# Four transformer layers on eight cores: self attention's stacks in two 64-row halves

**Profiler page.** How to read it: one execution, slowest core, us unless ns; L and a number is a source line. 1 busy time by engine, 2 the same in 40 slices (tenths; PEclk the granted TensorE clock), 3 DMA queues, 4 the chain that set the end, 5 groups by cost and what they waited for, 6 DMA issues and landing times.

```text
span 289.2 us, 8117 instructions; the slowest of 8 cores (286.7 to 289.2 us)
## 1 busy us (share of the span) xinstructions
PE 261.1 (90%) x2912; PEld 181.6 (63%) x2912; DVE 213.6 (74%) x867; ACT 199.3 (69%) x556; POOL 89.7 (31%) x140
## 2 busy tenths in 40 slices
PE   7789899999999999999988999866999999878775
PEld 3257575656757678786776776344779856634432
DVE  4959779978955346577999967999989989344341
ACT  5474846779899979979979864698563587506543
POOL 4100149410201544014547455747651000000100
PEclk9999979999999997999999879779999999999999
DMA  6999000000000000000000000000000000000000
GB/s 143 306 350 349 21 1 3 2 4 1 2 4 4 3 2 0 3 2 2 3 2 2 2 2 3 0 2 0 2 1 2 2 0 2 5 0 2 0 1 11
DMA packets 3032, 9.05 MB, mean 31 GB/s; under 512 B 739, under 2 KB 1968, under 8 KB 2608
## 3 DMA queue, kind: packets, MB, share of 16 engines
q1 hardware_dynamic: 2760, 8.48, 9.2%
q10 hardware_dynamic: 232, 0.05, 0.1%
HBM read 8.41 MB, written 0.07 MB: 29 GB/s over the span
## 4 chain that ended last, share of the span: by engine, by line
PE 61%; DVE 18%; ACT 12%; issue 6%; POOL 2%; DMA 1%; DVEq 0%; ACTq 0%
PE bank L1362 17%; PE outputs L1658 5%; PE bank L1378 4%; PE bank L1606 4%; PE bank L1475 4%; ACT PQ_others L1011 3%; PE outputs L1673 3%; PE bank L1500 3%; DVE mmax L1277 2%; ACT L894 2%; PE bank L1568 2%; PE bank L1414 2%; PE bank L1555 2%; ACT PT L912 2%; PE bank L1515 2%
## 5 line engine op out<-in xcount | busy, mean ns | idle before, releaser
L810 POOL TENSOR_TENSOR rstd<-veps,half_neg 128x1 f32<-128x1 f32 x27 | 15.2, 561 | 128.6 <-DVE veps L1079 128.5
L1277 DVE TENSOR_REDUCE mmax<-bank 128x1 f32<-128x512 f32 x64 | 40.6, 684 | 5.3 <-PE bank L1475 4.8
L910 ACT ACTIVATE PT<-bank 128x512 f32<-128x512 f32 x64 | 34.9, 602 | 9.1 <-PE bank L1606 8.7
L1011 ACT ACTIVATE PQ<-bank,shift 128x77 f32<-128x77 f32 (+2 forms) x96 | 28.7, 424 | 14.1 <-DVE shift L1284 11.9
L1011 ACT ACTIVATE PQ_others<-bank,shift 128x77 f32<-128x77 f32 (+1 forms) x144 | 33.3, 344 | 4.1 <-PE bank L1362 1.8
L1284 DVE TENSOR_REDUCE shift<-bank 128x4 f32<-128x308 f32 (+2 forms) x56 | 26.6, 514 | 8.1 <-PE bank L1515 4.9
L1169 DVE COPY PT<-bank 77x512 f32<-77x512 f32 (+2 forms) x32 | 21.4, 681 | 9.1 <-PE bank L1362 9.1
L1378 PE MATMUL bank<-spread_out 128*128 128x512 bf16 (+3 forms) x92 | 24.6, 357 | 2.8 <-ACT PQ_others L1011 2.0
L912 ACT ACTIVATE PT<-bank 77x512 f32<-77x512 f32 (+2 forms) x40 | 23.1, 606 | 4.3 <-PE bank L1362 3.5
L1362 PE MATMUL bank<-ident,PQ_others 128*77 128x128 f32 (+1 forms) x144 | 23.2, 302 | 2.7 <-ACT PQ_others L1011 2.6
L1606 PE MATMUL bank<-QS,KS 99*128 99x256 bf16 x128 | 20.5, 273 | 1.8 <-DVE ctxT L1335 1.3
(11 more groups left out here) (165 smaller groups left out, 596.5 us busy)
## 6 DMA issues: line engine op xcount, KB each, us to landing
W<-in_w SPq DMA_DIRECT2D x1, 1920.0 KB, 23.3
ada_then_heads<-in_ada SPq DMA_DIRECT2D x1, 1664.0 KB, 10.5
Wg<-in_raw SPq DMA_DIRECT2D x1, 1088.0 KB, 16.4
rows<-in_row SPq DMA_DIRECT2D x1, 896.0 KB, 13.7
context_then_hidden<-in_wc SPq DMA_DIRECT2D x1, 512.0 KB, 12.0
rope<-in_rope SPq DMA_DIRECT2D x1, 512.0 KB, 18.1
vrows<-in_vrow SPq DMA_DIRECT2D x1, 448.0 KB, 11.2
W<-in_w SPq DMA_DIRECT2D x1, 384.0 KB, 17.4
```

Source lines behind the costliest of these rows:

```text
L910: act.activation(to, frm, ACT.Exp, scale=SCALE).then_inc(ready_by_scalar.sem, 1)
L1011: ins = act.activation(unturned(b, n)[:, k], src[:, k], ACT.Exp, bias=shift[:, b, n % slots, i:i + 1], scale=1.0 if s == TOPK16 else -1.0)
L1277: dve.tensor_reduce(mmax[:, b, t, h:h + 1], src[:, :], AX, ALU.max).then_inc(empty, 1)
```

**Old kernel.**

| | before |
|---|---|
| time, median of 3 runs | 292.22 us |
| time of the profiled execution | 291.01 us |
| its span, slowest core | 289.2 us (cores 286.7 to 289.2) |
| TensorE busy | 261.1 us (90%) |
| TensorE weight loads | 181.6 us (63%) |
| VectorE busy | 213.6 us (74%) |
| ScalarE busy | 199.3 us (69%) |
| GpSimd busy | 89.7 us (31%) |
| mean granted TensorE clock of the slowest core | 0.965 |
| chain that ended last | PE 61%, DVE 18%, ACT 12%, issue 6% |

**Reference program.**

```python
# layer 0
qkv = modulate(_ln(x), shift_a, scale_a) @ W_qkv + b_qkv      # 16 heads of 8
attn_w = jax.nn.softmax(jnp.einsum('bhqd,bhkd->bhqk', q, k) * scale, axis=-1)
attn_out = jnp.einsum('bhqk,bhkd->bqhd', attn_w, v) @ W_proj + b_proj
x = x + gate_a[:, None] * attn_out
# layer 2
s = jnp.einsum('bqhd,bkhd->bhqk', q, k) * scale
s = jnp.where(mask, s, jnp.finfo(s.dtype).min)
a = jax.nn.softmax(s, axis=-1)
```

**Change tried.** The stacks now have eight slots of 8 rows per head, 64 rows: six products, a slot for the maxima and one empty. Even heads take rows 0 to 63, odd heads rows 64 to 127, so query stacks of layer 0 hold a pair without zeros, in half the tile. A layer 0 item is now four even or four odd heads; even and odd products are issued in turn. The rows of ones come with the key copy's bias. Each mT is stored by two DMAs. In layer 2 the query stacks keep zeros and products use all 128 rows. The tables of turns, banks and idle columns are new ones.

```diff
-SPREAD_SLOTS = 25
+STACK_SLOTS = 8
+PRODUCT_AT = (0, 1, 2, 3, 5, 6)
+MAXIMA_AT = 4
...
+def rows_of(odd):
+    return slice(odd * STACK_ROWS, (odd + 1) * STACK_ROWS)
...
 def item_range(s):
-    return [(g, kt, j) for g in range(G) for kt in range(T if s == SELF0 else 1) for j in range(HG // HI[s])]
+    if s == SELF0:
+        return [(2 * n + odd, kt, 0) for n in range(G // 2) for kt in range(T) for odd in range(2)]
+    return [(g, 0, j) for g in range(G) for j in range(HG // HI[s])]
...
-        spread_out = sb("spread_out", [P, H2, SPREAD_SLOTS, 2 * D], BF16)
+        spread_out = sb("spread_out", [P, H2, 2, 3, 2, STACK_SLOTS, D], BF16)
-        QS = sb("QS", [P, H, S], BF16)
+        QS = sb("QS", [P, H2, S], BF16)
...
# SyncE, maxima into the query stacks
-                    sp.dma_start(QS[QK_ROWS:ROWS, half * H2:(half + 1) * H2, b * SH:(b + 1) * SH], mT[:, b, half, :])\
-                      .then_inc(s_ms[b][half], 16)
+                    for odd in range(2):
+                        rows_ = slice(odd * 3 * PAIRS_A_BANK, (odd + 1) * 3 * PAIRS_A_BANK)
+                        sp.dma_start(four(QS, half, slice(b * SH, (b + 1) * SH))[maxima_rows(odd)], mT[rows_, b, half, :])\
+                          .then_inc(s_ms[b][half], 16)
...
# GpSimd
-            pool.memset(KS[QK_ROWS:ROWS, :, :].bitcast(F32), TWO_ONES).then_inc(s_ones, 1)
+            link(pool.memset(ones_rows_of_keys[:, :], 0.0))
+            for odd in range(2):
+                pool.memset(ones_rows_of_keys[maxima_rows(odd), :], 1.0).then_inc(s_ones, 1)
             def constants():
+                for i, part in ((1, 2), (0, 1), (0, 2)):
+                    set_spread(pool.tensor_copy, s_spread_rest, i, part)
...
# ScalarE
-                    act.copy(KS[0:QK_ROWS, x[2], :], src[0:QK_ROWS, :]).then_inc(empty, 1)
+                    act.activation(KS[:, x[2], :], src[:, :], ACT.Identity, bias=ones_rows_of_keys[:, :]).then_inc(empty, 1)
-                    for odd in range(2):
-                        ins = act.activation(QS[0:QK_ROWS, 2 * x[2] + odd, :], src[0:QK_ROWS, :], ACT.Identity,
-                                             scale=odd_rows[0:QK_ROWS, odd:odd + 1])
-                    ins.then_inc(empty, 1)
+                    act.copy(QS[:, x[2], :], src[:, :]).then_inc(empty, 1)
...
# VectorE, start
-            dve.memset(spread_all, 0.0).then_inc(s_zeros, 1)
+            dve.memset(spread_out[:, :, :, :, :, :, :].rearrange("p h i n o r d -> p (h i n o r d)"), 0.0).then_inc(s_zeros, 1)
...
# TensorE, a maximum's product
-                    ins = pe.matmul(to[:, :], QS[0:QK_ROWS, h, at:at + P], KS[0:QK_ROWS, h // 2, :],
+                    ins = pe.matmul(to[:, :], QS[rows_of(h % 2), h // 2, at:at + P], KS[rows_of(h % 2), h // 2, :],
                                     start=True, stop=True)
# TensorE, layer 0 scores
-                    for pair in range(HI[s] // 2):
-                        h = first + 2 * pair
-                        at = slice(pair * 2 * SH, (pair + 1) * 2 * SH)
-                        ins = pe.matmul(to[:, at].rearrange("p (h q) -> p h q", h=2),
-                                        KS[0:ROWS, h // 2, kt * P:(kt + 1) * P],
-                                        QS[0:ROWS, h:h + 2, b * SH:(b + 1) * SH], start=True, stop=True)
+                    def product(to, odd, i):
+                        pair, r = g // 2 * PAIRS_A_BANK + i, rows_of(odd)
+                        return pe.matmul(to[:, i * SH:(i + 1) * SH], KS[r, pair, kt * P:(kt + 1) * P],
+                                         QS[r, pair, b * SH:(b + 1) * SH], start=True, stop=True)
+                    if not odd:
+                        product(to, 0, 0)
+                        return
+                    even = bank(("ex", x[1], g - 1, kt, 0))
+                    for i in range(HI[s]):
+                        if i:
+                            ins = product(even, 0, i)
+                        if i == HI[s] - 1:
+                            ins.then_inc(scored.sem, 1)
+                        ins = product(to, 1, i)
```

More of the change, by code:

```diff
@@ L52, with slots_of, maxima_rows @@
 K_PART = [0, 1, 2, 0, 1, 0]
-SPREAD_SLOTS = 25
[L56 to L60, removed]
+STACK_SLOTS = 8
+PRODUCT_AT = (0, 1, 2, 3, 5, 6)
+MAXIMA_AT = 4
+assert MAXIMA_AT not in PRODUCT_AT
+def slots_of(i, part):
+    return [slot for slot, of in zip(PRODUCT_AT, (Q_PART, K_PART)[i]) if of == part]
 H2 = H // 2
 PAIRS_A_BANK = 4
-QK_ROWS = 2 * len(Q_PART) * D
-ROWS = QK_ROWS + 3
+STACK_ROWS = STACK_SLOTS * D
+assert 2 * STACK_ROWS == P
+def rows_of(odd):
+    return slice(odd * STACK_ROWS, (odd + 1) * STACK_ROWS)
+def maxima_rows(odd):
+    return slice(odd * STACK_ROWS + MAXIMA_AT * D, odd * STACK_ROWS + MAXIMA_AT * D + 3)
 GROUP_ROWS = P // G
@@ L149, in item_range, with head_of @@
 def item_range(s):
-    return [(g, kt, j) for g in range(G) for kt in range(T if s == SELF0 else 1) for j in range(HG // HI[s])]
+    if s == SELF0:
+        return [(2 * n + odd, kt, 0) for n in range(G // 2) for kt in range(T) for odd in range(2)]
+    return [(g, 0, j) for g in range(G) for j in range(HG // HI[s])]
+def head_of(item, i):
+    _, (s, _), g, _, j = item
+    return (g // 2) * 2 * HG + 2 * i + g % 2 if s == SELF0 else g * HG + j * HI[s] + i
 def block_of(x):
@@ L173, in pv_of @@
     _, u, g, kt, _ = item
[L174 to L179, removed]
+    return "pv", u, g | 1 if u[0] < SELF2 else g, kt
 def items_of(pv):
@@ L185, in items_of @@
     s = u[0]
-    if s == SELF0:
-        return [("ex", u, g, t, 0) for t in (kt - 1, kt)]
     if s < SELF2:
@@ L383 @@
 TAKEN = [
[L384 to L388, removed]
+    ("qreefrrggggrqeeggrrreeeeqggrrqrreggeerrrqeemmgqeeqeeooqmmmmmqggoooemfmmfggmmmmfmmffmmmggmmmhhhmo"
+     "omogffaoooaooaooohfhhooohhaoaooiiiihohhomffcmcmmcnnffnnmmffppffncnnnnnhcppkkkfnpapphphhnnnaknnhh"
+     "nnnnnnpppoanhnooopppoopppppacpppcbacbppbdcadbcbdajjjjcaannaicdnndiiinnmmmmllllmmbcappapcpbappkkd"
+     "kbadodakiiobodcodboodcibcdmcddimlclcbldkkbkmbmlmjmopjpppkbppndajjdodnnnonadnadblloboobccabbcjjla"
+     "plpjjccacnpnpppndancdnndabaaabcbdaaccdbdbbcdabaadcdddbcbbbddabbiiiiimimmmiiimmmmmiiiimimmmimimmm"
@@ L393 @@
      "immmaaaaaaaaaaiiiimaa"),
[L394 to L396 removed]
+    ("rrrrrrrrrregrrrrmmqoommmmooemmmmmmmmmmomgooaoooofooaoaoohiioiicmmmnnnnmppcnnncppnfkkpkpnannnnnnn"
+     "khoppnoppoppppapcpbpacbdbcajjajjdnicdiiimmnlmllplaccbpkkdaoakkbodidobicdidmmcciblllbkbmmkjolppmj"
+     "pnkkdjjadndooobolacbblpjaljcclpjppjpnnndnabcddbbdcabdabiiiimmiiiiimiiiimmiiimmmmaiiiimmmaaaaaiii"
@@ L404 @@
-    "450142231542315031450151231420315024351024320325032154054312132312540312540312543102430512305412",
-    "30521302153025341025341534021534012503142514203514203514201345201345201345201534",
+    "012345012345012354012435012540312540152431024510234510345210351024531024150324105342105342150341",
+    "235014250341025310425320145323021324354201354201354210352410324105130235041230512305123243102543",
+    "102540312405124305142053134124301250124350124350152145231402153420543205145145301435023542135023",
@@ L406 @@
+    "042105314351235415324302152305423042301450142510425351240403515524310524301524350231450145230154",
+    "35043524052405142305142041325043125043152430514230514230513402513402513402513240",
 ]
@@ L408 @@
     "000000000000000000000000000000000000000000000000000000000000000000000000000000000000000000000000",
[L409 to L412, removed]
+    "002000000000001003000000000000000000000000000000000000200000000000000000000000000000000000000000",
+    "000143003000700000000000000100000000000000000000000000000000000000010000000006000000010120000000",
+    "0000000000000300000100000100200000480670300000s0002000000030000003000012000000700000000000000000",
+    "0010000h0000000000000000000000000000000086l65000f330086l60000m66000f330085",
 ]
-LOAD_LATER = [0, 48, 114, 65, 50, 19, 10, 17, 11, 30, 72, 24]
+LOAD_LATER = [0, 31, 3, 50, 34, 5, 64, 14, 95, 34, 22, 15]
 PE_ORDER, DVE_ORDER, ACT_ORDER, POOL_ORDER = [order_of(engine, turns) for engine, turns in zip("TVSP", TAKEN)]
@@ L427, with scores_ended_by @@
 TURNS = [x[1] for x in PE_ORDER if takes_output(x)]
+def scores_ended_by(x):
+    _, u, g, kt, j = x
+    if u[0] != SELF0:
+        return [x]
+    return [("ex", u, g - 1, kt, j), x] if g % 2 else []
+SCORED = [y for x in ITEMS for y in scores_ended_by(x)]
 MATCHES = [(x[1], x[2] - 1 if x[0] == "tk" else NBLOCKS[TOPK16] - 1) for x in DVE_ORDER
@@ L579, in pixart_four_layers @@
         s_spread_k = sem("key_spread_set")
+        s_spread_rest = sem("rest_of_spread_set")
         s_ones = sem("ones_under_keys_set")
@@ L711, in spread, with set_spread, four @@
         def spread(i, part, pair):
[L713 to L723, removed]
+            return spread_out[:, pair, i, part].rearrange("p o r d -> p (o r d)")
+        spread_all = spread_out[:, 0].rearrange("p i n o r d -> p (i n o r d)")
+        eye_by_pair = ident[:, :].rearrange("p (o d h) -> p h o d", o=2, h=H2)
```

(100 more changed lines are left out.)

31 lines of the change are left out of this document (15 added, 16 removed).

**Outcome.** Run time went up by 1.5%.

| | before | after |
|---|---|---|
| time, median of 6 runs each | 292.01 us | 297.25 us |
| range | 290.32 to 292.87 | 293.18 to 298.59 |
| ratio, 95% interval | | 1.0147 [1.0105, 1.0189] |
| time of the profiled execution | 291.01 us | 293.18 us |
| its span, slowest core | 289.2 us | 291.4 us |

The interval leaves out executions over 1.5% above the fastest of the same kernel, here two of the six; the medians of all six are 1.8% apart.

A forecast was written before the change was run, and what follows sets the result against it. From 15 to about 98 us TensorE was taken as nearly always busy, VectorE close behind. Maxima -3.5, scores +1.6 and query copies -2.0 gave -3.9, rounded to -4 us: 288.0 us, 8 in 10 between 282.0 and 295.0.

The forecast's parts named there:

- the reordered tables: New tables of turns, banks and idle columns: no term of their own, only included when -3.9 was rounded to -4 us.
- The way to the other side: Layer 0 stacks: halves do not stream together, 256 small products cost 0.107 us each, about 300 us; slower by over 1% 0.18.
- Maxima's products: TensorE, 15 to about 98 us: even and odd neighbours stream together, at best 6.9 us less, 3.5 us taken.
- Score products: TensorE, 15 to about 98 us: 256 products with a weight load each, 15.4 instead of 13.8 us, +1.6 us.
- Query copies: ScalarE, 16 to 35 us: 16 masked copies become 8 plain ones, 5.5 us less, about 2 us on the path.
- The start: Zeroing the larger table takes 2.67 instead of 1.39 us, ending about 4.4 us when statistics start at 4.35: nothing added.

**Why the prediction was wrong.**

The prediction was 288.0 us, in a range of 282.0 to 295.0; the time was 297.25 us. It added up what the new stacks do and came to -4 us. The new stacks are worth 2.9 to 4.5 us; what the sum left out decided.

**The cause.** The new tables of turns and idle columns let TensorE's granted clock fall to 1.2 GHz at about 145 us. In the profiled execution it fell on all eight cores, on seven for 7 to 10 us and on one for 31 us, and only that core was slower than before. In each of the six executions at least one core had a mean clock under 0.95: 12 of 48 in all, at 289.6 to 296.8 us, while the median core took 285.8 us against 287.6 us before. The kernel waits for its slowest core. The kernel before fell in this stage on five of eight cores, but none for more than some 10 us, and none of 264 cores had a mean clock under 0.95. The old stacks with only the new tables took 299.75 us, so the tables do it without the stacks. The changed kernel with one piece given back its old idle columns, 1408 instead of 128 before the transpose that opens stream 2's top-16 stage, took 287.77 us, 1.4% less than the kernel before the change, with none of 32 cores under 0.95; three of eight still fell in its profile, for 7 us each. 512 more idle columns before each of 14 pieces from 138 to 158 us took 290.43 us; the same columns before 14 pieces some 40 us earlier left 7 of 80 cores low and took 295.36 us.

**The step that failed** is "Sum: -3.5 + 1.6 - 2.0 = -3.9, rounded with the reordered tables to -4 us": the reordered tables were rounded to nothing. Alone, with the old stacks, they moved the kernel from 291.95 to 299.75 us, and its median core from 287.6 to 288.65 us: nearly all of their cost lay on the cores whose clock stayed down. They needed a term of their own, and the clock was where to look for it: the profile before already had a granted clock of 0.88 from 30 to 40 us, and 0.86 from 150 to 175 us, in layer 1, on its slowest core, behind work whose tables the diff replaced from end to end.

**The way to the other side** was named wrongly as well: halves that do not stream together, with 256 small products at 0.107 us each. Eight of them add 0.33 to 0.40 us to the chain of waits, 0.041 us each at best.

**Maxima's products, -3.5 us expected**, because two neighbours in separate halves may stream together. Four add 0.54 instead of 0.86 us: at most 64 x 0.08 = 5.1 us. The mechanism holds: in the trace 20 pairs of the 64 products on the slowest core start within 0.02 us of each other; other neighbours lie 0.21 us apart in the median. At 0.215 us for the second of each pair that is an estimated 4.3 us of TensorE. How much of it reached the path was not measured by itself.

**Score products, +1.6 us expected**, 256 small products with a weight load each for 128 large ones. This term had the wrong sign. The estimate let one 0.06 us weight load follow the other. The scores of eight heads add 0.33 us at best where they added 0.44 us at best, 32 x 0.11 = 3.5 us less. The Trainium skill, page "TensorEngine Tiling (Array Packing)", section "Key Properties", says that tiles are independent and "can execute LdWeights and Matmul in parallel"; the trace agrees: 0.041 us for a load and a product is less than the assumed load alone.

**Query copies, -2 us on the path expected.** It was forecast that sixteen masked copies of 0.63 us would become eight of 0.57 us. Sixteen of 0.67 us became eight of 0.586 us. Key copies with the rows of ones as a bias take 0.687 instead of 0.574 us, 0.9 us for eight, which was not counted. What of this reached the path was not measured by itself.

**The start, nothing expected.** It costs 0.64 us: the larger table is zeroed in 2.62 instead of 1.39 us, which starts the statistics 0.27 us later, and the normalization of x takes 1.47 instead of 1.12 us while GpSimd copies parts of the table. The first transposes start at 8.87 instead of 8.23 us.

**The stacks together.** With the same tables and the same idle columns, the median core takes 284.05 us with the new stacks and 288.55 us with the old: 4.5 us less. With the new tables and no added idle columns it is 285.8 against 288.65 us, 2.9 us less. The sum had -4. That it lies between the two is in part luck: the score term was off by up to 5.1 us, and the start and the key copies were not counted. The gain of the stacks is shown; how it splits between maxima, scores and copies is only argued from the rows. Issuing the even and the odd score products apart instead of in turn did not change it (0.41 and 0.40 us for eight), but they overlapped in either order, so that run does not show what the overlap is worth.

**What stays open.** Why one core is back at the full clock after some 10 us and another, with the same program, after 30 us; and why so few columns at one place suffice. TensorE showed no idle time just before the fall, but products on 8 and 32 of 128 rows and 32-bit transposes. The Trainium skill, page "TensorE: Matmul & The Clock Gate", section "What's actually happening", says that the low clock is the default and activity releases it. The profiled execution with idle columns from 138 to 158 us agrees: 14 times 512 columns on all 128 rows, and the clock is 1.00 from 140 to 180 us on all eight cores. With the score products not in turn and the same columns, one core of eight still fell, from 144 to 162 us. The same page of the Trainium skill, section "HAM oscillation — how this bites in real kernels", lays falls to gaps in TensorE's work. Here the clock fell with 9.98 of 10 us shown busy, while six cores of the kernel before kept 1.00 from 140 to 160 us with 8.8 to 9.1 of 10 us busy; the measurement decides, with the reserve that the ends of products are modelled. Whether it is the few rows, the transposes or the 32-bit type that counts was not tried by itself. Nor is it shown that the order of the turns is harmless: the idle columns put back at one place are enough to take the loss away, and no run changed the order alone.

**What to carry to other kernels.**

When a diff replaces an order of work or a table of idle work, compare the granted clock by stretch and by core ahead of any sum of durations; with eight cores the time is that of the unluckiest one, and with one core execution in four low, every execution measured had a low core. If most cores got faster and the time got slower, look at one low core beside a sound one in the same execution. Idle columns that seem to cost 0.5 us can be worth over 9 us (297.25 to 287.77 us here), and the same kind of columns elsewhere was worth far less.

**What the runs showed of the hardware that was not expected.**

- TensorE's clock fell in a stretch that the profile shows as 9.98 of 10 us busy, and once down on a core it stayed through 150 to 170 us at 10.00 of 10 us busy.
- A fall of 7 to 10 us on seven cores and one of 31 us on the eighth, in the same program and execution, ended in spans of 283.4 to 285.8 and of 291.4 us.
- The share of busy time did not tell where the clock would fall: it held at 1.00 with 8.8 to 9.1 of 10 us busy in the kernel before, and fell with 9.98.
- Products on two 64-row halves need not be issued in turn to overlap: four even and then four odd ones spanned 0.41 us, in turn 0.40 us, where one alone takes 0.216 us from start to modelled end. An estimate for one after the other, with seven starts 0.055 us apart, the distance of the pairs in the trace, and 0.216 us for the last, is 0.60 us. In the trace TensorE starts them out of program order: the fourth even product starts seventh in 27 of 29 groups.
- A copy of 128x512 elements on ScalarE that adds one value for each row through the bias takes 0.1 us longer than a plain one (0.687 against 0.586 us).
